# Multi-hot embeddings: one transfer per batch group in place of two

### What does this kernel compute?

```python
def _multihot_emb(idx_int, W):
    x = idx_int.astype(jnp.float32)
    emb = jnp.einsum('bv,ev->be', x, W)
    return emb / jnp.sum(x, axis=1, keepdims=True)
rate_emb = emb_rate[rate_idx]                          # (2048, 64)
genre_emb = _multihot_emb(genre_idx, W_genre)          # 25 columns of 0 and 1
director_emb = _multihot_emb(director_idx, W_director) # 2186 columns
actors_emb = _multihot_emb(actors_idx, W_actor)        # 8030 columns
feats = jnp.concatenate((rate_emb, genre_emb, director_emb, actors_emb), axis=1)
return jnp.einsum('bf,ef->be', feats, W_lin) + b_lin   # (2048, 64) float32
```

### What was edited?

The stream of x is laid out in HBM as 16 groups of 128 rows with 10240 integers, in place of 32 slabs of 128 rows with 5120. The first 14 groups each come in one transfer into two neighbouring places of the ring, with one semaphore for the two. Such a transfer is issued once both of its slabs are free. Group 14, counted from 0, still comes slab by slab, and the last two slabs (group 15) come in the parts of before. The slow loop's addresses follow the new layout.

```diff
--- before.py
+++ after.py
@@ -117,7 +117,8 @@
         product_banks = [spare[0], spare[1], rates_ps[:, 0:GROUP, :], rates_ps[:, GROUP:2 * GROUP, :],
                          slots(acts[1]), slots(dg[1]), slots(acts[0]), slots(dg[0])]
 
-        landed = [sem(f"x_landed_{r}") for r in range(RING)]
+        landed = [sem(f"x_landed_{r}") for r in range(RING // SLABS)]
+        slab_landed = [sem(f"x_slab_landed_{h}") for h in range(SLABS)]
         next_landed = [sem(f"x_next_to_last_landed_{h}") for h in range(2)]
         last_landed = [sem(f"x_last_landed_{i}") for i in range(len(LAST_PARTS))]
         w_landed = [sem(f"w_landed_{i}") for i in range(2)]
@@ -171,12 +172,10 @@
                 with sp.Fori(0, NB) as q:
                     sp.wait_ge(wide_merged, past(3 * q))
                     sp.dma_start(wide_tail_raw, x_dirtail[:, bass.ds(q * P, P)]).then_inc(wide_tail_landed, 16)
-                    with sp.Fori(0, SLABS) as s:
-                        slab = sp.snap(q * SLABS + s)
-                        with sp.Fori(0, SLAB) as j:
-                            sp.wait_ge(wide_used, slab * SLAB + j + 1)
-                            sp.dma_start(wide_raw, x_stream[bass.ds(slab, 1), :, bass.ds(j * P, P)].rearrange("s p n -> (s p) n")
-                                         ).then_inc(wide_landed, 16)
+                    with sp.Fori(0, CHUNKS) as c:
+                        sp.wait_ge(wide_used, q * CHUNKS + c + 1)
+                        sp.dma_start(wide_raw, x_stream[bass.ds(q, 1), :, bass.ds(c * P, P)].rearrange("s p n -> (s p) n")
+                                     ).then_inc(wide_landed, 16)
                     sp.wait_ge(wide_merged, past(3 * q + 3))
                     sp.dma_start(rows[:, bass.ds(q, 1)], out_sb[:, 0:1, :]).then_inc(wide_stored, 16)
                     sp.wait_ge(wide_stored, 16 * q + 16)
@@ -184,30 +183,37 @@
 
         @block.gpsimd
         def _(pool):
-            def load(n):
-                nc.gpsimd.dma_start(ring[:, n % RING, :], x_stream[n]).then_inc(landed[n % RING], 16)
+
+            def load(q):
+                at = SLABS * q % RING
+                nc.gpsimd.dma_start(ring[:, at:at + SLABS, :].rearrange("p s n -> p (s n)"), x_stream[q]
+                                    ).then_inc(landed[at // SLABS], 16)
 
             load(0)
             nc.gpsimd.dma_start(tail_bf[:, :], x_dirtail[:, :]).then_inc(tail_landed, 16)
             nc.gpsimd.iota(row_no_i[:, :], [[0, 1]], base=0, channel_multiplier=1).then_inc(rate_step, 1)
-            for n in range(1, RING):
-                load(n)
+            for q in range(1, RING // SLABS):
+                load(q)
 
             def wait_free(n):
                 q, s = divmod(n - RING, SLABS)
                 pool.wait_ge(act_mm if s == SLABS - 1 else used, q + 1)
                 pool.wait_ge(checked, n - RING + 1)
 
-            for n in range(RING, TOTAL - 2):
+            for q in range(RING // SLABS, NB - 2):
+                wait_free(SLABS * q + SLABS - 1)
+                load(q)
+            for s in range(SLABS):
+                n = SLABS * (NB - 2) + s
                 wait_free(n)
-                load(n)
+                nc.gpsimd.dma_start(ring[:, n % RING, :], x_stream[NB - 2, :, s * SLAB * P:(s + 1) * SLAB * P]).then_inc(slab_landed[s], 16)
             wait_free(TOTAL - 2)
             for h in range(2):
                 nc.gpsimd.dma_start(ring[:, RING - 2, h * HALF * P:(h + 1) * HALF * P],
-                                    x_stream[TOTAL - 2, :, h * HALF * P:(h + 1) * HALF * P]).then_inc(next_landed[h], 16)
+                                    x_stream[NB - 1, :, h * HALF * P:(h + 1) * HALF * P]).then_inc(next_landed[h], 16)
             wait_free(TOTAL - 1)
             for i, (lo, hi) in enumerate(LAST_PARTS):
-                nc.gpsimd.dma_start(ring[:, RING - 1, lo * P:hi * P], x_stream[TOTAL - 1, :, lo * P:hi * P]
+                nc.gpsimd.dma_start(ring[:, RING - 1, lo * P:hi * P], x_stream[NB - 1, :, (SLAB + lo) * P:(SLAB + hi) * P]
                                     ).then_inc(last_landed[i], 16)
 
         @block.scalar
@@ -331,7 +337,10 @@
                                                ALU.mult, ALU.add).then_inc(act_merged, 1)
 
             def check(n):
-                dve.wait_ge(landed[n % RING], 16 * (n // RING) + 16)
+                if n >= SLABS * (NB - 2):
+                    dve.wait_ge(slab_landed[n % SLABS], 16)
+                else:
+                    dve.wait_ge(landed[n % RING // SLABS], 16 * (n // RING) + 16)
                 if n:
                     dve.wait_ge(checked, n)
                 else:
@@ -461,8 +470,10 @@
                         elif n == TOTAL - 2:
                             if j % HALF == 0:
                                 pe.wait_ge(next_landed[j // HALF], 16)
-                        elif j == 0:
-                            pe.wait_ge(landed[slot], 16 * (n // RING) + 16)
+                        elif j == 0 and q == NB - 2:
+                            pe.wait_ge(slab_landed[s], 16)
+                        elif j == 0 and s == 0:
+                            pe.wait_ge(landed[slot // SLABS], 16 * (n // RING) + 16)
                         if q == 0 and (c == 0 or (c + W_STREAM) % GROUP == 0):
                             pe.wait_ge(lo_done, (c + W_STREAM) // GROUP + 1)
                         if c < SHARED:
@@ -525,8 +536,8 @@
     x[full_d:full_d + ACT_TAIL] = a["r_actors_idx"][:, full_a:].T
     x[full_d + GENRE_AT:full_d + GENRE_AT + GENRES] = a["r_genre_idx"].T
     x[full_d + P:] = a["r_actors_idx"][:, 0:full_a].T
-    x = columns(x).reshape(SLABS, SLAB, P, NB, P).transpose(3, 0, 2, 1, 4)
-    stream = np.ascontiguousarray(x).reshape(TOTAL, P, SLAB * P)
+    x = columns(x).reshape(CHUNKS, P, NB, P).transpose(2, 1, 0, 3)
+    stream = np.ascontiguousarray(x).reshape(NB, P, CHUNKS * P)
     w = np.zeros((WSLOTS, E, P), a["L0_rec_W_actor"].dtype)
     w[W_GENRE, :, GENRE_AT:GENRE_AT + GENRES] = a["L0_rec_W_genre"]
     w[W_DIRTAIL, :, 0:DIR_TAIL] = a["L0_rec_W_director"][:, full_d:]
```

### What did one profiled run look like?

One profiled execution on the slowest core, in us unless ns is written; L12 is line 12 of the kernel. 1 busy time (PEld: TensorE's weight loads), 2 busy tenths in 40 slices (PEclk: granted clock), 3 DMA queues, 4 the chain that ended last, 5 costly groups with the idle time before them and its releaser, 6 DMA issues.

```text
span 212.2 us, 3333 instructions
## 1 busy us (share of the span) xinstructions
PE 152.6 (72%) x1436; PEld 141.3 (67%) x1436; DVE 146.3 (69%) x193; ACT 17.9 (8%) x32; POOL 20.5 (10%) x43
## 2 busy tenths in 40 slices
PE   0806955499999999688558556875855877845974
PEld 0706944499999999687547556865754767845862
DVE  6322899947999999985573738567473757637994
ACT  2202870000000000000000000000000000000043
POOL 7100000010101010001000000000014000000000
PEclk9975796556999999969979999698899797999999
DMA  7999999999999999999999999999999999999990
GB/s 204 308 308 223 214 216 215 216 216 216 217 216 217 216 217 214 217 212 218 214 215 216 216 217 216 216 216 216 217 216 216 217 214 216 216 215 206 210 228 18
DMA packets 6106, 45.72 MB, mean 215 GB/s; under 512 B 828, under 2 KB 1084, under 8 KB 2118
## 3 DMA queue, kind: packets, MB, share of 16 engines
q0 software_dynamic: 5360, 41.99, 94.5%
q1 hardware_dynamic: 732, 3.53, 4.4%
HBM read 86.97 MB, written 0.52 MB: 412 GB/s over the span
## 4 chain that ended last, share of the span: by engine, by line
DMA 57%; PE 4%; DVE 2%; POOL 1%; issue 1%; ACT 0%; ACTq 0%; DVEq 0%; POOLq 0%
DMA ring<-x_stream 57%; PE acts L421 4%; DVE seen L339 1%; POOL ring L210 1%; ACT junk L235 0%; DVE sums_dg L304 0%; DVE seen L382 0%; DVE out_sb L316 0%; DVE sums_act L304 0%; PE products L489 0%; DVE inv_dg L303 0%; DVE wide L385 0%; ACTq L61 0%; DVE out_sb L330 0%; DVE out_sb L319 0%
## 5 line engine op out<-in xcount | busy, mean ns | idle before, releaser
L421 PE MATMUL acts<-w_parts,ring 128*128 128x193 bf16 x1008 | 100.7, 262 | 19.9 <-DMA ring<-x_stream 19.7
L339 DVE TENSOR_TENSOR seen<-seen,ring 128x2560 uint32<-128x2560 uint32 x30 | 84.7, 2824 | 40.3 <-DMA ring<-x_stream 39.2
L421 PEld LDWEIGHTS acts<-w_parts,ring 128*128 128x128 bf16 x1008 | 93.4, 104 | 24.8 <-DMA ring<-x_stream 23.2
L421 PE MATMUL dirgen<-w_parts,ring 128*128 128x193 bf16 x288 | 29.9, 260 | 19.4 <-DMA ring<-x_stream 16.8
L421 PEld LDWEIGHTS dirgen<-w_parts,ring 128*128 128x128 bf16 x288 | 25.4, 102 | 22.0 <-DMA ring<-x_stream 18.3
L188 POOL DMA_DIRECT2D ring<-x_stream x30 | 16.0, 540 | 134.6 <-PE acts L421 71.2
L235 ACT ACTIVATE junk<-ring,minus_one 128x1536 bf16<-128x1536 uint16 (+1 forms) x2 | 2.3, 1148 | 156.1 <-DMA ring<-x_stream 156.1
L484 PE MATMUL rates<-small_sb,onehot 7*128 7x64 f32 x32 | 7.1, 418 | 4.2 <-DVE onehot L295 4.2
L484 PEld LDWEIGHTS rates<-small_sb,onehot 7*128 7x128 f32 x32 | 6.9, 326 | 4.6 <-DVE onehot L295 4.6
L437 PE MATMUL rates<-small_sb,w 128*128 128x128 f32 x18 | 4.4, 414 | 7.4 <-DMA w<-w_pairs 7.4
L437 PEld LDWEIGHTS rates<-small_sb,w 128*128 128x128 f32 x18 | 3.9, 315 | 7.7 <-DMA w<-w_pairs 7.7
(11 more groups left out here) (54 smaller groups left out, 62.6 us busy)
## 6 DMA issues: line engine op xcount, KB each, us to landing
ring<-x_stream POOLq DMA_DIRECT2D x30, 1280.0 KB, 39.5
w<-w_pairs SPq DMA_DIRECT2D x1, 2048.0 KB, 15.8
ring<-x_stream POOLq DMA_DIRECT2D x2, 640.0 KB, 43.8
ring<-x_stream POOLq DMA_DIRECT2D x2, 384.0 KB, 42.1
w<-w_pairs SPq DMA_DIRECT2D x1, 576.0 KB, 4.1
out<-out_sb SPq DMA_DIRECT2D x1, 480.0 KB, 6.1
small_sb<-small SPq DMA_DIRECT2D x1, 259.0 KB, 4.3
ring<-x_stream POOLq DMA_DIRECT2D x1, 256.0 KB, 44.1
```

What stands on the lines that cost most here:

```text
L339: nc.vector.tensor_tensor(seen[:, :], seen[:, :], ring[:, n % RING, :].bitcast(U32), ALU.bitwise_or).then_inc(checked, 1)
L421: return nc.tensor.matmul(region[:, t, 0:MOVING], entries, w_parts[0:rows, slot, 0:MOVING], start=start, stop=False, skip_group_check=True)
```

### How long did it take before?

| what | value |
|---|---|
| time, median of 3 runs | 213.87 us (213.67 to 214.27) |
| the profiled execution | 214.03 us, its span 212.2 us |
| TensorE matmul busy | 152.6 us (72%) |
| VectorE busy | 146.3 us (69%) |
| ScalarE, GpSimd busy | 17.9 us, 20.5 us |
| queue of the x transfers | 5360 packets, 41.99 MB, 94.5% of 16 engines' span |
| queue of the weights and the output | 732 packets, 3.53 MB, 4.4% |
| chain that ended last | DMA of x into the ring 57%, TensorE 4%, VectorE 2% |

### Did it help?

Run time went up by 0.75%.

The changed kernel takes 215.4 us (median, 214.79 to 216.46) beside 213.87 us (213.57 to 214.27) for the kernel before on the same chip: the ratio is 1.0075, with a 95% interval of 1.0061 to 1.0089. The change makes the kernel about 1.5 us slower. The span of the profiled execution goes from 212.2 to 213.7 us.

A forecast was written before the change was run, and what follows sets the result against it. The prediction took the transfer of x to bound the kernel where the change acts. It summed 213.87 us before, less 0.7 for fewer rows and completions, plus 0.3 at the start, to about 213.5 us, range 212.6 to 215.1.

The forecast's parts named there:

- What bounds the kernel, the transfer of x: Where the change acts: slabs of 1280 KB land 6.07 us apart, and VectorE and TensorE wait for them.
- Fewer rows and completions: Over 14 groups, 112 rows fewer per DMA engine and 14 completions fewer take at most 0.7 to 1.0 us off.
- the sum: Whole kernel: 213.87 us less 0.7 saved plus 0.3 for the start, about 213.5 us.
- The weights, which share the DMA engines with the first x load: At the start: x rows of 1.5 us instead of 0.76 delay the weights by 8 x 0.76, about 6 us.
- The fifth group's load leaves near 58.8 us: First ring reload: goes out only when slab 1 is used, at 52.83 plus 6, about 58.8 us.
- The eight slabs that fill the ring at the start run out at 60.5 us: Before the first reload: 96.89 - 6 x 6.07 = 60.5 us, just enough for the slowest engine; likeliest cost 0 to 0.5 us.
- The forecast's way to slower: At the start: weights 8 us late rather than 6, queue dry near 60 us, never given back, about 215.3 us.

### Why was the prediction wrong?

The main cause of the measured outcome: the queue of the x transfers runs dry once. Its rows end between 57.96 and 59.26 us, and the next start at 60.06, because the first reload of the ring leaves only at 58.82 us: it waits for both slabs of the first group, whose products wait for weights that come 5.7 us later than before. The gap costs about 2.2 us of transfer in a kernel whose time is the transfer of x; the longer rows then give back some 0.7 us, and 1.5 us remain. With the first group alone brought by slab again the kernel took 213.19 us (0.9967 of before, 0.9955 to 0.9978); with the fifth group alone by slab it took 213.24 us; with only the first group whole and the first reload made to wait for both slabs it took 216.29 us.

- *What bounds the kernel, the transfer of x.* Right. A gap of 2.2 us in it comes out at the end: 215.4 us for the change against 213.19 us with the first group brought by slab, which has no gap, is 2.2 us.
- *Fewer rows and completions save at most 0.7 to 1.0 us, 0.7 in the sum.* Right. With 13 whole groups and no gap (the first group by slab) the kernel is 0.72 us faster than before (213.91 to 213.19); with the same layout in HBM and only the first group whole it is as before, so the layout is not what saves.
- *The weights, which share the DMA engines with the first x load, are delayed by about 6 us, because an engine takes rows of two queues in turn.* Right: 15.8 to 21.5 us, 5.7 more. The DMA records of the changed kernel show the turns: from 4.50 us on, 16 rows of x of 1.53 us and 16 rows of weights of 0.62 us come in alternation, eight times; before, the row of x in each turn took 0.77. The Trainium skill says the like in "DMA: Bandwidth & Descriptors", section "Queues, rings and completion order": each engine goes round the queues that have work and takes a whole packet from one before it turns to the next. This trace agrees on the turns, and a turn here is one row.
- *The fifth group's load leaves near 58.8 us.* Right: 58.82.
- *The eight slabs that fill the ring at the start run out at 60.5 us, which "just suffices for the slowest engine" when the next load leaves at 58.8, at a cost of 0 to 0.5 us.* This step failed. In the changed kernel even the slowest of the 16 engines was through with these slabs at 59.26 us, and the first of them at 57.96. The load issued at 58.82 had its first row under way at 60.06, 1.2 us later, a term that the sum did not have, and its first rows took 2.19 us on average instead of 1.53; why they did is open. The cost was 2.2 us, where the sum had 0.3.

Why 60.5 misled: it was reckoned back from the moment at which VectorE saw slab 13 land, and a slab has landed when the last of 16 engines has brought its share. In the kernel before, the engines' counts on the semaphore of the eighth slab came from 58.42 to 60.45 us. So 60.5 was the slowest engine of the kernel before; the others were done up to 2 us earlier, and in the changed kernel the counts came from 58.27 to 59.55. The bytes, which take all engines together, stood in the windows of the kernel before, of which these four stretches are enough (GB/s in the last column, each row counted where it starts):

```profile
0.00:10.00 10.00, 4.36 (x20) 4.01 (x20) 5.24 (x11) 2.10 (x3) 5.19 (x14) 1.00 0.84 248
10.00:20.00 10.00, 2.61 (x12) 2.46 (x12) 1.45 (x3) 1.64 (x4) 0.00 (x0) 0.67 1.05 278
20.00:30.00 10.00, 9.40 (x72) 9.13 (x71) 8.68 (x14) 7.71 (x15) 0.00 (x0) 0.82 1.02 214
30.00:60.00 30.00, 23.23 (x184) 21.63 (x183) 24.91 (x29) 2.34 (x5) 1.59 (x3) 0.72 1.03 216
```

They add up to 2.48 + 2.78 + 2.14 + 6.48 = 13.88 MB by 60 us. All that is queued before the first reload is eight slabs of 1280 KB and 2971 KB of weights and small inputs, 13.53 MB together. So the last of these rows has started 0.35 MB earlier, at 0.216 MB/us about 1.6 us before 60, at 58.4. A load that leaves at 58.82 and moves its first row at 60.06 is then too late. The forecast's way to slower (queue dry near 60 us, 215.3 us) was this mechanism at nearly this time, but it was tied to weights that come 8 us late; 5.7 us were enough.

Neither half does harm alone. With only the first group whole, the weights were as late (21.5 us), but the first reload waited for one slab, left at 50.08 us, and the kernel took 213.87 us, the ratio to before 1.0001 (0.9991 to 1.001). With the weights early and all later groups whole, the first reload left at 52.46 us, also in time.

### What carries over to other kernels?

When a transfer is made larger, ask two things besides its own speed: who shares its engines, because a neighbour on another queue waits behind longer rows, and when the buffer's first reload can leave, because it now waits for the larger piece. Reckon the moment at which the queue runs dry from bytes moved against bytes queued, and not from when a consumer sees a piece land, which tells of the slowest DMA engine alone; and add the time from issue to first bytes, 1.2 us here. Here the remedy was to keep small pieces at one place, either the very first load or the first reload: each makes the kernel 0.3% faster than it was, where the change as it stands is 0.75% slower.

### What did the runs show of the hardware?

- Rows of 20480 bytes in SBUF instead of 10240 save little: over a long steady stretch of one profiled execution each, 12.10 us for a whole group against 12.18 for two slabs, so eight more rows on each engine and one more completion cost some 0.08 us, less than 1%. The times agree in size: 0.72 us for 13 groups is 0.06 us each.
- The 16 DMA engines are not equally far. In the kernel before, the last rows of the eighth slab ended from 58.11 us on the first engine to 60.11 on the last, and each engine's count on the semaphore came about 0.3 us after its last row (58.42 to 60.45). The Trainium skill ("DMA: Bandwidth & Descriptors", section "Anatomy of one DMA — SWDGE (gpsimd) path") states a fixed cost of about 2.0 us for each transfer, most of it between the last byte and the semaphore. The records here show 0.3 us from the end of the last row to the count, and the measurement decides.
- From the issue of the late reload at 58.82 us to its first row at 60.06, 1.2 us pass; in the kernel with only the first group whole and the first reload made to wait, it is the same (59.36 to 60.59). The Trainium skill (the same page, section "Specifications") gives about 1 us to the first byte for transfers issued by GpSimd; these two traces are near it. The very first load of the changed kernel took longer, 3.2 us (issued at 1.25, first row at 4.50).
